# Where the products of one stage wait: four PSUM banks for products, three for turned pairs

## The chip, the cores and the metric

One core of a Trainium2 chip runs the whole program. The metric is device time in microseconds (us), and of several timed runs the median is taken. Engines are called TensorE (PE, matrix products; PEld is its loading of weights), VectorE (DVE), ScalarE (ACT), GpSimd (POOL) and SP, the queue that issues most transfers. PSUM, the memory that TensorE writes its results to, has eight banks here, each of 128 partitions by 512 numbers (f32).

## The reference

There are 100,000 rows of 256 numbers, 25,000 edges sorted by destination, and one weight matrix of four blocks:

```python
cur = x; feats = [x]
for _ in range(3):
    cur = segment_sum(edge_weight[:, None] * cur[src], dst, n_nodes)
    feats.append(cur)
y = concat(feats, axis=1) @ shared_weight + output_bias     # 1024 x 256 weights
out = layernorm(x + y)                                      # over a row's 256 numbers
```

For most rows no edge ends there, so that `x + y` is `x` times one block (with the identity added to it) plus the bias. This dense part is done for all rows. The rows at which edges end get the sum of the other three blocks, called `u`, added before they are normalised.

## The kernel before

**The dense part.** Rows go in units of 512 (195 of them), a unit in two pairs of 256 rows. For a pair p, TensorE turns the rows (`turn_pair`, line 1464, four transposes into one bank), ScalarE copies the turned columns out of PSUM (`copy_xT`, line 1172), TensorE multiplies them by the weights (`multiply_part`, line 1475, eight matmul records a pair), VectorE copies the product out of PSUM and adds the bias (`copy_y`, line 1829), and measures mean and variance (`unit_stats`, line 1835). ScalarE normalises (`normalise`, line 1185), and SP stores the unit. All this runs through the whole program, woven by hand into the stages that handle the edges: a stage's step has eight slots, and each engine's program says in which slot which part stands. Nothing is scheduled at run time; engines wait for one another through semaphores only.

**The last stage** starts at unit 111 (`D_UNIT`), pair 222 (`LAST_PAIR`). Its steps handle eight tiles of 128 rows with edges each, together with four dense units, so one pair a slot. Steps 3 to 19 are the *kept* steps: their tiles' rows have already been normalised and stored; they are gathered back, multiplied by the deviation of their row, `u` is added (`c_restore`, line 2671), and they are measured (line 2676), normalised again (line 1398) and scattered. Steps from 20 on, from unit 179, are *fresh*: there the rows of x are turned and multiplied a second time, in four banks of PSUM (`ps_tail`).

**Deviations.** For a kept step d, TensorE picks the deviations of its rows with short products of 56 columns (`spread_std`, line 1759), 24 a step. They stand in the last four slots of step d - 1, six in each, and go into a bank of `ps_u`. They read a table of marks, which VectorE writes in two halves in the third and fourth slot of that same step (`mark_parts`, line 2476). In the first two slots of step d VectorE multiplies the result by a mask (`pick_std`, line 2638) and sums it.

**Order on TensorE.** In slot k of a step that begins at pair P, TensorE does the first three parts of the product of pair P + k - 1, then turns pair P + k + 1, then does the last part of the product, and in the last four slots six spreads follow. ScalarE in slot k copies the turned pair P + k + 1. VectorE in slot k copies the product of pair P + k - 1.

**What waits for what.** In the last stage, turned pairs take turns in two banks (`ps_xT`, `ps_list`), their copies in three places in SBUF (`xT[0]`, `xT[1]`, `zeros`), and products in two banks (`ps_y`). So a turn waits until the pair two before has been copied by ScalarE, and a product waits until the product two before has been copied by VectorE:

```python
def multiply_part(p, q, rows=P):
    if q == 0:
        ...
        pe.wait_ge(xT_copied, p + 1)
        until(pe, y_copied, p - 1)
```

The first spread of a step waits for both halves of the marks (`parts_hot`) and for the multiplication that last read its bank (`std_picked`); there are two such banks in alternation.

Of the kernel before, what the change touches and what calls it, by code (L numbers as in the profile page):

```python
def gnn_program(nc, x, src, dst, edge_weight, weight, bias, out):
# [8 lines left out]
    N, D = x.shape  # L10
    E = src.shape[0]
    P = 128
# [117 lines left out]
    with ctx:  # L130
# [24 lines left out]
        xT = [sb(f"xT{k}", [P, 2 * D]) for k in range(2)]  # L155
        stats = [sb(f"stats{k}", [P, RPP, 6]) for k in range(STEP)]
# [157 lines left out]
        ps_xT_last = (ps_xT, ps_list)  # L314
        xT_last = (xT[0], xT[1], zeros[:, 0:2 * D])
        cT_last = [cT[k // 2][:, k % 2 * D:(k % 2 + 1) * D] for k in range(4)]
        LAST_PAIR = 2 * D_UNIT
        ps_std = (ps_u[0], ps_u[1])
# [201 lines left out]

        def turned_bank(p):

            return (ps_xT, p) if p < LAST_PAIR else (ps_xT_last[p % 2], p if p == LAST_PAIR else p - 1)

        def columns_of(p):

            if p < LAST_PAIR:
                return xT[p % 2], p - 1
            return xT_last[(p - LAST_PAIR) % 3], p - 1 if p < LAST_PAIR + 2 else p - 2

# [624 lines left out]
        def _(act):  # L1155
# [3 lines left out]
            LAST_PAIRS_AT = {FOUR: {q: q + 1 for q in range(Q)}, STEP: {1: 1, 2: 2, 3: 3, 5: 4, 6: 5, 7: 6}}  # L1159
# [7 lines left out]
            def copy_xT(p, rows=P):  # L1167
                columns, multiplied = columns_of(p)
                act.wait_ge(xT_psum, p + 1)
                until(act, y_psum, multiplied)  # L1170
                view = [t[:, :].rearrange("p (q c) -> p q c", c=P)[:, :, 0:rows] for t in (columns, turned_bank(p)[0])]
                act.copy(view[0], view[1]).then_inc(xT_copied, 1)  # L1172
# [18 lines left out]
            def dense_slot(dense, q):  # L1191
                off, units, turns, before = dense

                def has_rows(i):

                    return i >= -off and (i > -3 or before >= STEP)

                if q in ROWS_AT[units] and ROWS_AT[units][q][0] == -3 and has_rows(-3):
                    u, slot, turn, k = unit_at(off - 3, turns)
                    normalise(u, k, slot, turn, 1)  # L1200
                if off >= D_UNIT:
                    j = LAST_PAIRS_AT[units].get(q)
                    if off == D_UNIT and q == 0:
                        copy_xT(LAST_PAIR)
                    if j is not None and 2 * off + j < 2 * UNITS:
                        copy_xT(2 * off + j)
                elif q in PAIR_AT[units]:
                    copy_xT(2 * off + PAIR_AT[units][q])
                if q in ROOTS_AT[units] and has_rows(ROOTS_AT[units][q]):
                    u, slot, turn, k = unit_at(off + ROOTS_AT[units][q], turns)  # L1210
                    roots(u, k)
                if q in ROWS_AT[units]:
                    i, half = ROWS_AT[units][q]
                    if i > -3 and has_rows(i):
                        u, slot, turn, k = unit_at(off + i, turns)
                        normalise(u, k, slot, turn, half)
# [234 lines left out]
        def _(pe):  # L1451
            pe.wait_ge(identity_ready, 1)

            def turn_pair(p, slot, half, turn, rows=P):

                if half == 0:
                    pe.wait_ge(x_loaded[slot], 16 * turn + 16)
                bank, copied = turned_bank(p)
                until(pe, xT_copied, copied)
                for r in range(2):  # L1460
                    for c in range(KC):
                        at = (2 * half + r) * D + c * P
                        q = r * KC + c
                        last = pe.transpose(bank[:, q * P:q * P + rows], x_ring[slot][0:rows, at:at + P],  # L1464
                                            ident[0:rows, 0:rows])
                last.then_inc(xT_psum, 1)

            def multiply_part(p, q, rows=P):
                if q == 0:
                    if p == 0:  # L1470
                        pe.wait_ge(w0_ready, KC)
                    pe.wait_ge(xT_copied, p + 1)
                    until(pe, y_copied, p - 1)
                r, c = q // KC, q % KC
                last = pe.matmul(ps_y[p % 2][0:rows, r * D:(r + 1) * D], columns_of(p)[0][:, q * P:q * P + rows],  # L1475
# [4 lines left out]
            def dense_slot(dense, q):  # L1480
# [4 lines left out]
                for m in range(units * q, units * q + units):  # L1485
# [4 lines left out]
                    if m % 4 == 3 and LAST_PAIR <= pair + k < 2 * UNITS - 1:  # L1490
                        u, slot, turn, place = unit_at(off + (k + 1) // 2)
                        turn_pair(pair + k + 1, slot, (k + 1) % 2, turn)
# [236 lines left out]
            def turn_d(n, q, d):  # L1729
# [5 lines left out]
                if n < KEPT + G:  # L1735
                    pe.wait_ge(std_picked, picks_before(KEPT_STEPS))
                else:
# [12 lines left out]
            def spread_std(d, q):  # L1750

                if q == 0:
                    pe.wait_ge(parts_hot, 2 * d + 2)
                    pe.wait_ge(std_split, 1 + 4 * splits_before(max(d - 1, 0)))
                    until(pe, std_picked, picks_before(d - 1))
                first, end = kept_window(d)
                cols = RPP * (end - first)
                for m, part in enumerate(std_parts):
                    last = pe.matmul(ps_std[d % 2][:, WCOLS * q:WCOLS * q + cols], part_hot[:, q * P:(q + 1) * P],
# [45 lines left out]
        def _(dve):  # L1805
# [20 lines left out]
            def copy_y(p, u, k, half, rows=P):  # L1826
                dve.wait_ge(y_psum, p + 1)
                until(dve, normed, u - STEP + 1)
                dve.tensor_tensor(y_ring[k][0:rows, half * 2 * D:(half + 1) * 2 * D], ps_y[half][0:rows, :],  # L1829
# [803 lines left out]
            def pick_std(d):  # L2633
# [4 lines left out]
                dve.tensor_tensor(window_view(d, picked_out), window_view(d, ps_std[d % 2][:, 0:Q * WCOLS]),  # L2638
# [167 lines left out]
```

## Time and profile before

| | |
|---|---|
| timed, median of 3 runs | 1546.35 us (1545.07 to 1552.69) |
| profiled execution: span from first to last instruction | 1792.6 us, longer than the timed runs; no other time of it is stated |
| TensorE / VectorE / ScalarE / GpSimd busy | 84% / 67% / 60% / 60% of the span |
| granted TensorE clock, mean | 0.941 |
| moved by the DMA engines | 410.75 MB |

Busy shares are averages over stages that have different limits. "Remote" or "another core or an unknown queue" means that an engine was released by something that the profile does not name; "issue" means that it waited for nothing that the profile shows. Matmuls are pipelined, and the ends of their records are modelled.

### The profile page before, as it was taken

The numbers are of one execution on the slowest core, as the hardware profiler recorded it, in microseconds if no ns is written. First come the engines' busy times: TensorE is split into PE (matmuls) and PEld (weight loads), VectorE is DVE, ScalarE is ACT, GpSimd is POOL, SyncE is SP. The second block draws the span as 40 slices with busy tenths as digits, with TensorE's granted clock in tenths as the row PEclk, the third lists the DMA queues.
The fourth block names the chain that finished last, engine by engine and source line by source line (L and its number), as shares of the span: only waits on it lengthen the run. The fifth ranks groups of instructions, "written<-read, shape, count | busy, mean of one in ns | idle before, by whom it ended". The sixth has DMA issues, their size and how long they took to land. (4 is left out here: it accounts for less than half of the span.)

```text
span 1792.6 us, 30951 instructions
## 1 busy us (share of the span) xinstructions
PE 1502.6 (84%) x7990; PEld 1239.2 (69%) x7990; DVE 1202.8 (67%) x4923; ACT 1083.3 (60%) x2674; POOL 1068.1 (60%) x1047
## 2 busy tenths in 40 slices
PE   7879888889888897679979998998878777778995
PEld 6767777777777775457757876876656666666784
DVE  6756566656565666777655665568879788877664
ACT  5656666656666662237755555656667666666675
POOL 4556656656666653745654777745656656656544
PEclk9999999999999997779999999999899899989997
DMA  7767777767777766348866877788887878877763
GB/s 261 224 213 222 232 219 235 225 213 239 222 231 232 223 215 189 86 151 282 268 221 188 239 218 209 192 245 280 281 271 268 269 254 274 285 254 255 238 223 120
DMA packets 214375, 410.75 MB, mean 229 GB/s; under 512 B 31044, under 2 KB 137533, under 8 KB 214202
## 3 DMA queue, kind: packets, MB, share of 16 engines
q1 hardware_dynamic: 164582, 311.03, 51.9%
q0 software_dynamic: 48624, 97.04, 19.7%
q8 instruction: 67, 1.10, 0.3%
q10 hardware_dynamic: 996, 0.72, 0.2%
q14 instruction: 106, 0.87, 0.2%
HBM read 227.02 MB, written 194.09 MB: 235 GB/s over the span
## 5 line engine op out<-in xcount | busy, mean ns | idle before, releaser
L1475 PE MATMUL ps_y<-w_sb,xT 128*128 128x256 f32 x2680 | 727.9, 401 | 70.1 <-DVE y_ring L1829 50.5
L1475 PEld LDWEIGHTS ps_y<-w_sb,xT 128*128 128x128 f32 x2680 | 500.2, 200 | 138.0 <-issue 54.3
L1829 DVE TENSOR_TENSOR y_ring<-ps_y,bias 128x512 f32<-128x512 f32 x391 | 269.0, 688 | 273.3 <-remote 137.2
L1185 ACT ACTIVATE o_ring<-y_ring,shift,rstd 128x256 f32<-128x256 f32 (+1 forms) x782 | 422.5, 590 | 0.0
L1835 DVE BATCH_NORM_STATS2 stats<-y_ring 128x6 f32<-128x256 f32 (+1 forms) x782 | 291.8, 416 | 4.2
L903 POOL DMA_INDIRECT tails_found<-tail_keys,table_idx x200 | 201.6, 1008 | 147.2 <-issue 60.9
L1172 ACT COPY xT<-ps_xT 128x512 f32<-128x512 f32 x279 | 160.3, 575 | 210.0 <-remote 128.5
L903 POOL DMA_INDIRECT rows_in<-in_x,gather_idx x200 | 200.6, 1003 | 128.7 <-issue 64.0
L903 POOL DMA_INDIRECT rows_in<-out_rows,early_node x160 | 164.6, 1029 | 156.2 <-DVE sums L2671 96.2
L907 POOL DMA_INDIRECT out_rows<-u_out,early_node x173 | 177.7, 1027 | 96.4 <-issue 50.0
L1464 PE MATMUL ps_xT<-ident,x_ring 128*128 128x128 f32 x1228 | 198.6, 287 | 27.1 <-ACT xT L1172 15.9
L1559 PE MATMUL ps_u<-w_sb,cT 128*128 128x256 f32 x788 | 214.9, 397 | 1.1 <-issue 1.1
L1464 PEld LDWEIGHTS ps_xT<-ident,x_ring 128*128 128x128 f32 x1228 | 154.5, 148 | 62.8 <-issue 28.3
L1537 PE MATMUL ps_sum<-rows_in,sels 128*128 128x256 f32 x394 | 126.6, 403 | 80.1 <-ACT rows_in L1236 47.8
L1236 ACT COPY rows_in<-ps_sum 1x256 f32<-1x256 f32 x282 | 99.7, 353 | 136.5 <-remote 72.4
L2059 DVE COPY u_out<-ps_u 128x512 f32<-128x512 f32 x80 | 55.3, 692 | 183.0 <-issue 110.3
L1559 PEld LDWEIGHTS ps_u<-w_sb,cT 128*128 128x128 f32 x788 | 148.0, 198 | 19.6 <-issue 2.2
L1537 PEld LDWEIGHTS ps_sum<-rows_in,sels 128*128 128x128 f32 x394 | 69.2, 192 | 108.9 <-issue 101.9
L1475 PE MATMUL ps_y<-w_sb,zeros 128*128 128x256 f32 x448 | 124.7, 403 | 21.7 <-DVE y_ring L1829 17.6
L1176 ACT ACTIVATE std_all<-mean_var,eps 128x4 f32<-128x4 f32 x196 | 58.4, 298 | 80.2 <-issue 40.3
L1475 PEld LDWEIGHTS ps_y<-w_sb,zeros 128*128 128x128 f32 x448 | 81.3, 201 | 36.4 <-issue 17.7
L1398 ACT ACTIVATE u_out<-sums,cshift,crstd 128x256 f32<-128x256 f32 x173 | 101.6, 590 | 0.0
(352 smaller groups left out, 2301.0 us busy)
## 6 DMA issues: line engine op xcount, KB each, us to landing
x_ring<-in_x SPq DMA_DIRECT2D x195, 512.0 KB
out_rows<-o_ring SPq DMA_DIRECT2D x195, 512.0 KB
c_rows<-sums SPq DMA_DIRECT2D x49, 512.0 KB
u_rows<-u_out SPq DMA_DIRECT2D x49, 512.0 KB
keys_bc<-u_rows SPq DMA_DIRECT2D x21, 512.0 KB
listed<-u_rows SPq DMA_DIRECT2D x14, 512.0 KB
c_list_rows<-sums SPq DMA_DIRECT2D x11, 512.0 KB
u_out<-c_list_rows SPq DMA_DIRECT2D x44, 128.0 KB
```

The source lines that it names most:

```text
L903: pool.indirect_dma_start(dest, None, table, bass.IndirectOffsetOnAxis(ap=index, axis=0), bounds_check=bound, oob_is_err=False).then_inc(s ...
L907: pool.indirect_dma_start(table, bass.IndirectOffsetOnAxis(ap=index, axis=0), source, None, bounds_check=bound, oob_is_err=False).then_inc ...
L1172: act.copy(view[0], view[1]).then_inc(xT_copied, 1)
L1185: last = act.activation(o_ring[slot][0:rows, r * D:(r + 1) * D], y_ring[k][0:rows, r * D:(r + 1) * D], ACT.Identity, bias=shift[k][0:rows, ...
L1236: act.copy(rows_in[row][0:1, :], last_row).then_inc(carry_ready, tiles)
L1398: act.activation(co[q], cy[q], ACT.Identity, bias=cshift[half][:, k:k + 1], scale=crstd[half][:, k:k + 1]).then_inc(cnormed, 1)
L1464: last = pe.transpose(bank[:, q * P:q * P + rows], x_ring[slot][0:rows, at:at + P], ident[0:rows, 0:rows])
L1475: last = pe.matmul(ps_y[p % 2][0:rows, r * D:(r + 1) * D], columns_of(p)[0][:, q * P:q * P + rows], w_sb[:, c, :], start=c == 0, stop=c == ...
L1537: pe.matmul(ps_sum[e // 2 % 2][:, e % 2 * D:(e % 2 + 1) * D], sel[q % G][:, :], rows_in[q][:, :], start=True, stop=True).then_inc(summed, ...
L1559: last = pe.matmul(ps_u[1][:, r * D:(r + 1) * D], cT[j % 2][:, at:at + P], w_sb[:, KC + c, :], start=c == 0, stop=c == KC - 1)
L1829: dve.tensor_tensor(y_ring[k][0:rows, half * 2 * D:(half + 1) * 2 * D], ps_y[half][0:rows, :], bias2[0:rows, :], ALU.add).then_inc(y_copie ...
L1835: last = dve.bn_stats(stats[k][0:rows, r, :], y_ring[k][0:rows, r * D:(r + 1) * D])
```

## The change

In the kept steps, from pair 222 up to pair 352 (`DEEP_END` is 353, five pairs before the first fresh step), products take turns in four banks (`ps_y[0]`, `ps_y[1]`, `ps_sum[0]`, `ps_sum[1]`) and turned pairs in three (`ps_xT`, `ps_list`, `ps_u[1]`). The turned columns have a fourth place in SBUF (`xT_more`). In slot k TensorE now turns pair P + k + 2 and ScalarE copies that pair, one pair further ahead than before. The short products for deviations have one bank (`ps_u[0]`), so the first of a step also waits for the multiplication of the step before. From pair 353 on everything is as before, and the first turn of a fresh step waits for the last use of `ps_u[1]` and `ps_sum`. Which bank and place a pair has, which pair had it before, and in which slot a pair is turned, is written into tables when the program is built.

```diff
+        xT_more = sb("xT_more", [P, 2 * D])
...
-        ps_xT_last = (ps_xT, ps_list)
-        xT_last = (xT[0], xT[1], zeros[:, 0:2 * D])
+        LAST_PAIR = 2 * D_UNIT
+        DEEP_END = 2 * D_OFFS[KEPT_STEPS] - 5
+        y_bank, y_before, turned_in, turned_before, columns_in, columns_before = {}, {}, {}, {}, {}, {}
+        y_user, turned_user, columns_user = {}, {}, {}
+        for pair in range(PAIRS):
+            deep = LAST_PAIR <= pair < DEEP_END
+            bank = (ps_y[0], ps_y[1], ps_sum[0], ps_sum[1])[pair % 4] if deep else ps_y[pair % 2]
+            y_bank[pair], y_before[pair] = bank, y_user.get(id(bank), -1)
+            y_user[id(bank)] = pair
+            if deep:
+                bank = (ps_xT, ps_list, ps_u[1])[pair % 3]
+            else:
+                bank = ps_xT if pair < LAST_PAIR else (ps_xT, ps_list)[pair % 2]
+            turned_in[pair], turned_before[pair] = bank, turned_user.get(id(bank), -1)
+            turned_user[id(bank)] = pair
+            place = pair % 2 if pair < LAST_PAIR else 2 + (pair - LAST_PAIR) % 4
+            place = (0, 1, 0, 1, 2, 3)[place]
+            columns_in[pair], columns_before[pair] = (xT[0], xT[1], zeros[:, 0:2 * D], xT_more)[place], columns_user.get(place, -1)
+            columns_user[place] = pair
+        turns_at = {}
+        for pair in range(LAST_PAIR, DEEP_END):
+            turns_at[pair] = (pair + 2,) if pair > LAST_PAIR else (pair + 1, pair + 2)
+        turns_at[DEEP_END - 1] = (DEEP_END,) if DEEP_END - 1 > LAST_PAIR else ()
+        for pair in range(DEEP_END - 2, 2 * UNITS - 1):
+            turns_at[pair] = tuple(t for t in (pair + 1,) if all(t not in turns_at[j] for j in range(LAST_PAIR, pair)))
+        LAST_SUM_PAIR = max(pair for pair in y_bank if y_bank[pair] in ps_sum)
+        LAST_U_PAIR = max(pair for pair in turned_in if turned_in[pair] is ps_u[1])
...
-        ps_std = (ps_u[0], ps_u[1])
+        ps_std = ps_u[0]
...
             def copy_xT(p, rows=P):
-                columns, multiplied = columns_of(p)
                 act.wait_ge(xT_psum, p + 1)
-                until(act, y_psum, multiplied)
+                until(act, y_psum, columns_before[p] + 1)
...
                 if off >= D_UNIT:
-                    j = LAST_PAIRS_AT[units].get(q)
                     if off == D_UNIT and q == 0:
                         copy_xT(LAST_PAIR)
-                    if j is not None and 2 * off + j < 2 * UNITS:
-                        copy_xT(2 * off + j)
+                    for p in turns_at.get(2 * off + q, ()):
+                        copy_xT(p)
...
-                bank, copied = turned_bank(p)
-                until(pe, xT_copied, copied)
+                bank = turned_in[p]
+                until(pe, xT_copied, turned_before[p] + 1)
...
                     pe.wait_ge(xT_copied, p + 1)
-                    until(pe, y_copied, p - 1)
+                    until(pe, y_copied, y_before[p] + 1)
...
-                    if m % 4 == 3 and LAST_PAIR <= pair + k < 2 * UNITS - 1:
-                        u, slot, turn, place = unit_at(off + (k + 1) // 2)
-                        turn_pair(pair + k + 1, slot, (k + 1) % 2, turn)
+                    if m % 4 == 3:
+                        for p in turns_at.get(pair + k, ()):
+                            u, slot, turn, place = unit_at(p // 2)
+                            turn_pair(p, slot, p % 2, turn)
...
                 if n < KEPT + G:
                     pe.wait_ge(std_picked, picks_before(KEPT_STEPS))
+                    pe.wait_ge(xT_copied, LAST_U_PAIR + 1)
+                    pe.wait_ge(y_copied, LAST_SUM_PAIR + 1)
...
-                    until(pe, std_picked, picks_before(d - 1))
+                    until(pe, std_picked, picks_before(d))
...
-                    last = pe.matmul(ps_std[d % 2][:, WCOLS * q:WCOLS * q + cols], part_hot[:, q * P:(q + 1) * P],
+                    last = pe.matmul(ps_std[:, WCOLS * q:WCOLS * q + cols], part_hot[:, q * P:(q + 1) * P],
```

## Rows read from the trace of the kernel before

**Rows 1.** The page: head, and the chain that ended last by engine.

```profile
span 1792.6 us, 30951 instructions
...
PE 19%; DVE 14%; issue 6%; another core or an unknown queue 5%; ACT 1%; DMA 1%; POOL 1%; DVEq 0%; POOLq 0%; ACTq 0%
```

**Rows 2.** Stretch of the kept steps: length, busy PE, PEld, DVE, ACT, POOL, clock, DMA.

```profile
1205.00:1640.00 435.00, 345.00 (x1969) 278.75 (x1967) 354.78 (x1338) 280.67 (x616) 264.03 (x256) 0.93 0.82 271
```

**Rows 3.** Line 2638: how often, duration min/median/max in ns, first and last start.

```profile
L2638 DVE TENSOR_TENSOR sels<-ps_u,matches x17: 614/615/618, 1199.0 to 1621.8; 128x448 f32<-128x448 f32 x17
```

**Rows 4.** Groups of DVE, 1199 to 1622 us: busy, mean ns, idle before, released by.

```profile
L1829 DVE TENSOR_TENSOR y_ring<-ps_y,bias 128x512 f32<-128x512 f32 x129 | 88.6, 687 | 74.5 <-remote 54.5 <-PE ps_y L1475 12.7 <-issue 7.1
...
L2671 DVE SCALAR_TENSOR_TENSOR sums<-rows_in,row_std,keys_bc 128x256 f32<-128x256 f32 x63 | 29.4, 466 | 0.5 <-issue 0.4
```

**Rows 5.** Timeline of DVE, one step: start us, length us, instruction, idle before.

```profile
1377.36 0.69 DVE L1829 TENSOR_TENSOR y_ring<-ps_y,bias 128x512 f32<-128x512 f32 x1 [0.51 <-remote]
1377.97 0.61 DVE L2638 TENSOR_TENSOR sels<-ps_u,matches 128x448 f32<-128x448 f32 x1
...
1386.96 0.48 DVE L2476 TENSOR_SCALAR fixed_parts<-src_f,part_number 128x512 bf16<-128x512 uint8 x1
...
1391.43 0.69 DVE L1829 TENSOR_TENSOR y_ring<-ps_y,bias 128x512 f32<-128x512 f32 x1
...
1396.58 0.69 DVE L1829 TENSOR_TENSOR y_ring<-ps_y,bias 128x512 f32<-128x512 f32 x1
```

**Rows 6.** Timeline of PE in the same step, one slot.

```profile
1387.50 0.33 PE L1759 MATMUL ps_u<-passes_out,fixed_parts 128*128 128x56 bf16 x6 [1.22 <-DVE fixed_parts L2476]
1387.66 1.54 PE L1475 MATMUL ps_y<-w_sb,xT 128*128 128x256 f32 x6
1389.04 0.60 PE L1464 MATMUL ps_xT<-ident,x_ring 128*128 128x128 f32 x4
1389.48 0.60 PE L1475 MATMUL ps_y<-w_sb,xT 128*128 128x256 f32 x2
...
1390.07 1.54 PE L1475 MATMUL ps_y<-w_sb,xT 128*128 128x256 f32 x6
```

**Rows 7.** Timeline of PE before one long wait of DVE.

```profile
1334.86 0.33 PE L1759 MATMUL ps_u<-passes_out,fixed_parts 128*128 128x56 bf16 x6 [1.19 <-issue]
...
1336.84 0.60 PE L1475 MATMUL ps_y<-w_sb,zeros 128*128 128x256 f32 x2
...
1340.23 0.22 PE L1759 MATMUL ps_u<-passes_out,fixed_parts 128*128 128x56 bf16 x2 [0.28 <-issue]
```

**Rows 8.** Timeline of DVE: the first, one, and the last of eight long waits.

```profile
1239.35 0.69 DVE L1829 TENSOR_TENSOR y_ring<-ps_y,bias 128x512 f32<-128x512 f32 x1 [4.25 <-remote]
...
1343.14 0.69 DVE L1829 TENSOR_TENSOR y_ring<-ps_y,bias 128x512 f32<-128x512 f32 x1 [4.26 <-remote]
...
1589.35 0.69 DVE L1829 TENSOR_TENSOR y_ring<-ps_y,bias 128x512 f32<-128x512 f32 x1 [4.29 <-remote]
```

**Rows 9.** Short stretches: a packed step, a wait, what follows it, another wait.

```profile
1377.40:1399.00 21.60, 18.56 (x115) 14.84 (x115) 21.38 (x81) 16.00 (x37) 13.63 (x14) 1.00 0.87 290
1338.88:1343.14 4.26, 1.29 (x13) 0.93 (x11) 0.01 (x1) 0.04 (x1) 2.59 (x3) 1.00 0.97 292
1343.90:1350.50 6.60, 6.52 (x23) 5.25 (x24) 6.30 (x25) 5.37 (x13) 3.05 (x3) 0.53 0.51 153
...
1585.10:1589.30 4.20, 1.17 (x11) 0.78 (x9) 0.00 (x0) 0.00 (x0) 2.54 (x3) 0.96 0.97 344
```

**Rows 10.** Timeline of PE after the wait, one slot.

```profile
1343.98 2.90 PE L1475 MATMUL ps_y<-w_sb,xT 128*128 128x256 f32 x6 [3.53 <-DVE y_ring L1829]
...
1348.68 2.21 PE L1475 MATMUL ps_y<-w_sb,zeros 128*128 128x256 f32 x6
```

**Rows 11.** Waits, 1205 to 1640 us: total us, times, longest us.

```profile
PE ps_y L1475 <- DVE y_ring L1829: 51.7, 33, 5.2
...
PE ps_u L1759 <- DVE fixed_parts L2476: 10.9, 8, 2.6
```

More of the change, by code:

```diff
@@ L311, in gnn_program @@
         ps_tail = ps_u + ps_sum
-        ps_xT_last = (ps_xT, ps_list)
-        xT_last = (xT[0], xT[1], zeros[:, 0:2 * D])
+        LAST_PAIR = 2 * D_UNIT
[23 more added lines that the diff above has]
+            turns_at[pair] = tuple(t for t in (pair + 1,) if all(t not in turns_at[j] for j in range(LAST_PAIR, pair)))
+        assert sorted(t for ts in turns_at.values() for t in ts) == list(range(LAST_PAIR + 1, 2 * UNITS))
+        LAST_SUM_PAIR = max(pair for pair in y_bank if y_bank[pair] in ps_sum)
+        LAST_U_PAIR = max(pair for pair in turned_in if turned_in[pair] is ps_u[1])
         cT_last = [cT[k // 2][:, k % 2 * D:(k % 2 + 1) * D] for k in range(4)]
-        LAST_PAIR = 2 * D_UNIT
-        ps_std = (ps_u[0], ps_u[1])
+        ps_std = ps_u[0]
         ps_early = ps_sum[1][:, 0:G * WCOLS]
@@ L519, in gnn_program @@
         tail_rows = [ap[UNITS * UROWS:N, :].rearrange("(p r) d -> p (r d)", r=TAIL_RPP) for ap in (x, out)]
[L521 to L529, printed above, removed]
         def list_count(m, groups):
@@ L1158, in _ @@
                        PAIR: {0: 0, 2: 1, 4: 2, 6: 3}, 1: {0: 0, 4: 1}}
-            LAST_PAIRS_AT = {FOUR: {q: q + 1 for q in range(Q)}, STEP: {1: 1, 2: 2, 3: 3, 5: 4, 6: 5, 7: 6}}
             ROOTS_AT = {FOUR: {1: -1, 3: 0, 5: 1, 7: 2}, STEP: {2: -1, 4: 0, 7: 1}, PAIR: {2: -1, 6: 0}, 1: {4: -1}}
@@ L1167, in copy_xT @@
             def copy_xT(p, rows=P):
-                columns, multiplied = columns_of(p)
                 act.wait_ge(xT_psum, p + 1)
-                until(act, y_psum, multiplied)
-                view = [t[:, :].rearrange("p (q c) -> p q c", c=P)[:, :, 0:rows] for t in (columns, turned_bank(p)[0])]
+                until(act, y_psum, columns_before[p] + 1)
+                view = [t[:, :].rearrange("p (q c) -> p q c", c=P)[:, :, 0:rows] for t in (columns_in[p], turned_in[p])]
                 act.copy(view[0], view[1]).then_inc(xT_copied, 1)
@@ L1472, in multiply_part @@
                     pe.wait_ge(xT_copied, p + 1)
-                    until(pe, y_copied, p - 1)
+                    until(pe, y_copied, y_before[p] + 1)
                 r, c = q // KC, q % KC
-                last = pe.matmul(ps_y[p % 2][0:rows, r * D:(r + 1) * D], columns_of(p)[0][:, q * P:q * P + rows],
+                last = pe.matmul(y_bank[p][0:rows, r * D:(r + 1) * D], columns_in[p][:, q * P:q * P + rows],
                                  w_sb[:, c, :], start=c == 0, stop=c == KC - 1)
@@ L1828, in copy_y @@
                 until(dve, normed, u - STEP + 1)
-                dve.tensor_tensor(y_ring[k][0:rows, half * 2 * D:(half + 1) * 2 * D], ps_y[half][0:rows, :],
+                dve.tensor_tensor(y_ring[k][0:rows, half * 2 * D:(half + 1) * 2 * D], y_bank[p][0:rows, :],
                                   bias2[0:rows, :], ALU.add).then_inc(y_copied, 1)
@@ L2637, in pick_std @@
                 dve.wait_ge(cols_hot, 2 + picks_before(d) + 1)
-                dve.tensor_tensor(window_view(d, picked_out), window_view(d, ps_std[d % 2][:, 0:Q * WCOLS]),
+                dve.tensor_tensor(window_view(d, picked_out), window_view(d, ps_std[:, 0:Q * WCOLS]),
                                   col_hot[:, :, 0:RPP * (end - first)], ALU.mult).then_inc(std_picked, 1)
```

## The prediction, made before the change was run

> **What bounds the kernel now.** I read the page first, then the stretch of the kept steps alone, then one undisturbed step and one disturbed step on VectorE and TensorE.
>
> The page gives a span of 1792.6 us, and a chain in which no engine has the lion's share: 11% of it is "issue" and "another core or an unknown queue", that is, time for which the profile names no work [rows 1]. The timed runs have a median of 1546.35 us. So the profiled execution is 246.3 us longer than a timed one; the page states no time for it beside its span. 11% of 1792.6 is 197 us. Keep these two numbers in mind: most of what the profiled execution has too much is of the size of the time that the chain can't explain.
>
> The change touches the kept steps. Their stretch runs from about 1205 to 1640 us [rows 2]: in 435 us VectorE (DVE) is busy 354.8 us, TensorE (PE) 345.0, ScalarE 280.7, GpSimd 264.0, and the DMA engines have a share of 0.82. VectorE multiplies the window of deviations once a step, 17 times from 1199.0 to 1621.8 us [rows 3]; 422.8 us over 16 intervals is 26.4 us a step. In the same 16 steps VectorE sits idle 74.5 us before the copy that takes a product out of PSUM (line 1829), and next to nowhere else [rows 4]: 4.7 us a step. Without them a step is 26.4 - 4.7 = 21.7 us of VectorE work, packed.
>
> One step shows this packed state: copies of neighbouring pairs stand 19.2 us apart over seven pairs (1377.36 to 1396.58), 2.75 us each [rows 5], and over that stretch VectorE is busy 21.38 of 21.60 us [rows 9]. TensorE in the same step: 1.38 us of products, 0.44 of transposes, 0.43 of products, 0.16 of spreads, so 2.41 us for a pair in the four slots that have spreads (1387.66 to 1390.07) and 2.25 in the others [rows 6]. A step of it is 4 x 2.41 + 4 x 2.25 = 18.6 us. **So undisturbed, VectorE sets the pace, and TensorE has 3.1 us to spare in a step.**
>
> The disturbed steps: eight times VectorE waits 4.24 to 4.32 us before a copy, the first until 1239.35, the last until 1589.35 [rows 8]. In the one until 1343.14 TensorE's records say that the product had been done at 1336.84 + 0.60 = 1337.44, and that it went on with two pairs' worth up to 1340.45 [rows 7]; VectorE, though, was let go only at 1343.14, and by nothing that the profile names ("remote"). Over the next 6.6 us the granted clock was 0.53, so nearly throughout the lower of the two levels, 1.2 GHz [rows 9], and a pair with its spreads took 1348.68 - 1343.98 = 4.70 us [rows 10].
>
> **The change part by part.**
>
> *Four banks for products instead of two.* It adds no instruction. A product of pair p waited for the copy of p - 2, now for that of p - 4. What it removes is TensorE's waiting on VectorE, 51.7 us in 33 waits [rows 11], of an engine that isn't the pace. For VectorE it can only remove the idle time before line 1829. In an undisturbed step that is at most 21.60 - 21.38 = 0.22 us, 3.5 us over 16 steps. The upper bound is all of it, 74.5 us; the lower is nothing. By names, 12.7 us were released by a product and 54.5 by "remote" [rows 4].
>
> *Turns two pairs ahead, three banks, four places for turned columns.* The same turns and copies, one slot earlier. ScalarE's copy for pair p + 2 stands in the slot where that for p + 1 stood and waits for the turn in the same slot of TensorE, so no engine waits on a later one than before. ScalarE is busy 281 of 435 us [rows 2] and has room. At the stage's start one turn (0.44 us) and one copy come forward, and at the end they are saved. SP issues loads at most a pair earlier, behind the same stores; nothing in this stretch waits for a load. I take nothing for all of it.
>
> *One bank for deviations.* The first spread of a step now waits also for the step's own multiplication out of that bank. That starts at 1377.97 and ends at 1378.58, while the spread starts at 1387.50 [rows 5, 6]. It is hidden behind the wait for the marks (line 2476), whose second half ends at 1386.96 + 0.48 = 1387.44, and it would cost at most those 0.6 us if that cover went. Nothing.
>
> *What the change leaves.* This same wait for the marks. TensorE may not pass the first spread, in the fifth slot of a step, before VectorE has marked in its fourth. So once in every step TensorE is pulled back to one pair ahead, whatever banks it has. It waited there already: eight waits of 10.9 us in all, up to 2.6 [rows 11]. In the changed kernel the 3.1 us that TensorE saves will collect at this place. And of the disturbed step shown, the wait of VectorE falls on the first product behind this very spread (1334.86, then the product that ends at 1337.44) [rows 7], where TensorE has no lead yet. I take the eight long waits to be of this kind: 8 x 4.27 = 34.2 us that four banks don't cover. The other 74.5 - 34.2 = 40.3 us they can.
>
> *The sum.* Against the profiled span: 1792.6 less 0 to 40.3 us. I expect the next profile's span near 1755. Against the timed runs it hangs on one question: do the long waits happen there too? The profiled execution is 246 us too long; if the kept steps run packed in a timed one, they give 16.5 x 4.7 = 77 us of it, which is just their share by length (435 / 1792.6 x 246 = 60 us) and a little more. And no engine's work explains why a product that was done at 1337.44 is seen at 1343.1. I therefore hold most of these waits to belong to the profiled execution. Then the timed kernel is paced by VectorE in this stage already, and the gain is that of an undisturbed step: 3.5 us, less about 1 us for a lower clock now and then. **1546.35 - 2.5 = 1544 us.**
>
> The Trainium skill, NOTIFIC — Programmer's Manual, section "When the ring fills", names stalling the producer as one of three things that a trace ring can do when it is full. No run here shows which one applies; it would fit a span that is longer under the profiler.
>
> **The rivals.**
>
> *The long waits are real (faster).* For it: they show in a stretch where the DMA share is 0.97 in both long waits shown, against 0.87 in the packed one [rows 9]; a busy DMA is no effect of the profiler alone. Against it: the 246 us. Then 40.3 us go, 1546 - 40 = 1506 us; were the ones behind the spread covered as well, 74.5 go, 1472 us.
>
> *TensorE's waiting collects and its clock falls (slower).* Place: the first spread of a step. TensorE now waits there in one piece for what it earlier waited in small pieces, up to 3.1 us. After the recorded wait of 3.53 us the granted clock was 0.53 [rows 9, 10]. The price: VectorE needs the first product behind the spread at 1391.43 and has it at 1390.08, 1.35 us early [rows 5, 6]. At the low clock that pair takes 4.70 instead of 2.41 us, 0.94 us too late; of the 6.6 us of low clock 1.9 are left for the next pair, which adds 0.94 less the 0.16 by which a VectorE slot of 2.57 exceeds 2.41: 1.7 us a step. Low clock also costs TensorE some 3.3 us of work, so the next wait is gone and it can hit every second step: 8 x 0.94 to 8 x 1.7, 7.5 to 14 us, 1554 to 1560; every step would be 27 us. It decides as soon as the wait at the spread is long enough to lower the clock in more than a few steps. Against it: the wait of 1.22 us at the spread of the packed step left the clock at 1.00 [rows 6, 9].
>
> The Trainium skill, TensorE: Matmul & The Clock Gate, section "A second HAM failure mode: psum-queue depth-cycling", describes just this: cycling through PSUM banks leaves TensorE idle in small pieces, and the clock swings between its levels. By it the loss would be the price above; the trace agrees in so far as the low clock shown follows 3.53 us in which TensorE has no record [rows 10].
>
> *The DMA engines are the bound (no change).* At 21.7 us a step the stretch's 271 GB/s would be 271 x 26.4 / 21.7 = 330 GB/s; the busiest stretch shown has 344 at a share of 0.97, the packed one 290 at 0.87 [rows 2, 9]. If so, no bank helps: 1546 us.
>
> **How the numbers follow.** A measurement of this kernel can tell about 0.5%, 7.7 us, from no change. VectorE paces already: 0.44, 1541 to 1549, point 1544. DMA bound: 0.10, the same times. Long waits real: 0.26, 1472 to 1530 about 1506. Clock falls: 0.14, 1552 to 1573. What I have not seen, a late wait in the hand-over at the stage's ends: 0.06, slower. So faster 0.26, same 0.54, slower 0.20. The likeliest case's own range is 1541 to 1549. The range that leaves out no more than 2 in 10 runs from 1504, just below the real-waits case, to 1561, the clock case at every second step.
>
> **What would show it.** In the next profile: products writing ps_sum, VectorE's idle time before its copy down from 74.5 to 35 to 45 us with waits of over 4 us left behind the first spread; TensorE's wait on the marks up from 10.9 us to 30 or more; the kept steps nearer 24 than 26.4 us; a packed step still 21.7 us. Clock: granted share below 0.93 in this stretch speaks for the slower case. I am wrong if the timed median falls by tens of us, which would make the waits real, or if a packed step shortens, which would mean that VectorE's work was not the pace.

## The result, and the profile after

The changed kernel takes 1550.66 us (median of 20 runs, 1548.35 to 1555.9), the kernel before 1548.62 us in the same rounds (20 runs, 1544.93 to 1552.69). The ratio is 1.0019, interval 1.0010 to 1.0028; it isn't the quotient of the two medians, which is 1.0013. So the kernel is slower by 1.5 to 4.3 us, within the 0.5% that was called no change, but on the other side of it than the forecast of 1544.0, which was counted down from 1546.35, the median of the first three runs.

The page of the changed kernel (span, busy shares, chain by engine) answers to [rows 1]:

```profile
span 1553.7 us, 30950 instructions
...
PE 1423.4 (92%) x7990; PEld 1219.7 (79%) x7990; DVE 1206.0 (78%) x4923; ACT 1076.9 (69%) x2674; POOL 1070.8 (69%) x1047
...
PE 22%; DVE 17%; issue 6%; DMA 2%; ACT 1%; DVEq 0%; POOLq 0%; POOL 0%; ACTq 0%
```

"Another core or an unknown queue" has left the chain, and the span is 239 us shorter than that of [rows 1]. That is no work of the change: the timed runs did not move so. Its stretch of kept steps, from the first to the last multiplication of the window (line 2654 now, [rows 2, 3] before):

```profile
1049.40:1399.10 349.70, 308.15 (x1929) 262.32 (x1928) 343.57 (x1302) 270.69 (x598) 253.65 (x243) 0.97 0.96 326
```

VectorE is busy 343.57 of 349.70 us, and before its copies out of PSUM (now line 1845; groups of VectorE in this stretch, busy and mean ns, then idle) little is left of the 74.5 us of [rows 4]:

```profile
L1845 DVE TENSOR_TENSOR y_ring<-ps_y,bias 128x512 f32<-128x512 f32 x65 | 44.4, 684 | 2.3 <-issue 2.3
L1845 DVE TENSOR_TENSOR y_ring<-ps_sum,bias 128x512 f32<-128x512 f32 x64 | 43.8, 684 | 1.9 <-PE ps_sum L1488 1.7
```

If the profile of before is taken at its word, the change removed 70 us, and the timed runs contradict it. So the first question is what the kernel before looks like in another profiled execution.

### The profile page after: what moved, and what is told of

The parts are those of the page before. It is cut to its first block and busy times, and to the rows that moved or that the text cites. A ratio compares the mean times of both kernels' runs of the same rounds, so it can differ in the third digit from the quotient of the medians.

```text
span 1553.7 us, 30950 instructions
## 1 busy us (share of the span) xinstructions
PE 1423.4 (92%) x7990; PEld 1219.7 (79%) x7990; DVE 1206.0 (78%) x4923; ACT 1076.9 (69%) x2674; POOL 1070.8 (69%) x1047
## 5 line engine op out<-in xcount | busy, mean ns | idle before, releaser
L1488 PE MATMUL ps_y<-w_sb,xT 128*128 128x256 f32 (+1 forms) x1928 | 506.1, 392 | 11.8 <-DVE y_ring L1845 9.2
L1488 PEld LDWEIGHTS ps_y<-w_sb,xT 128*128 128x128 f32 (+1 forms) x1928 | 356.0, 197 | 54.0 <-issue 7.7
L1845 DVE TENSOR_TENSOR y_ring<-ps_y,bias 128x512 f32<-128x512 f32 (+1 forms) x325 | 224.0, 689 | 141.2 <-PE ps_y L1488 127.9
L1573 PE MATMUL ps_u<-w_sb,cT 128*128 128x256 f32 x788 | 206.2, 384 | 0.0
L1477 PE MATMUL ps_xT<-ident,x_ring 128*128 128x128 f32 x1140 | 178.1, 280 | 15.2 <-ACT xT L1186 9.0
L1186 ACT COPY xT<-ps_xT 128x512 f32<-128x512 f32 x254 | 145.0, 571 | 58.0 <-PE ps_xT L1477 57.9
L1477 PEld LDWEIGHTS ps_xT<-ident,x_ring 128*128 128x128 f32 x1140 | 139.8, 144 | 40.0 <-ACT xT L1186 12.5
L1488 PE MATMUL ps_sum<-w_sb,xT 128*128 128x256 f32 x528 | 143.8, 403 | 0.0
L1488 PEld LDWEIGHTS ps_sum<-w_sb,xT 128*128 128x128 f32 x528 | 97.6, 200 | 9.7
L1237 ACT ACTIVATE sign_out<-first_keys,source_key 128x197 bf16<-128x197 f32 x200 | 90.6, 453 | 0.0
```

The costliest lines, as they stand in the source:

```text
L1488: last = pe.matmul(y_bank[p][0:rows, r * D:(r + 1) * D], columns_in[p][:, q * P:q * P + rows], w_sb[:, c, :], start=c == 0, stop=c == KC - 1)
L1573: last = pe.matmul(ps_u[1][:, r * D:(r + 1) * D], cT[j % 2][:, at:at + P], w_sb[:, KC + c, :], start=c == 0, stop=c == KC - 1)
```

## The experiments

Two measures are used. One is the timed ratio to the kernel before, with its 95% interval. The other is finer: two stretches of the profile, the last 15 kept steps (from the second to the last multiplication of the window) and what lies behind them up to the end of the span. Between two profiles of one kernel they repeat to 0.1 us (before) or 1.3 us (after), while the stages in front of them shift the start by up to 6.5 us (the second multiplication starts at 1063.82 to 1070.34 us). The table at the end adds two short pieces in front of them.

**1. The kernel before, profiled twice more** (no edit).

> The kernel before, unchanged, profiled once more. Theory A (VectorE paces the kept steps; the waits of over 4 us belonged to the profiled execution of 1792.6 us): where the profiled span comes out near the timed 1549 us, VectorE's idle time before its copy in the kept steps is under 10 us instead of 74.5, a step is 21.6 to 22 us, and TensorE's waiting is spread over many small pieces. Rival B (the waits are the kernel's own and four banks removed them): at a span near 1550 us they are still there, a step is over 24 us, and the 246 us that the first profile had too much came from other stages.

> The kernel before once more, for a third profile. In the second one VectorE waited 1.58 us at the first kept step for a load (next_f, in front of the marks) and 0.65 us for a product behind the first spread; the profiles of the changed kernels show 0 to 0.5 us for the load. If that load's wait is the kernel's, it is there again at 1 us or more, and the change gains it; if it is chance, it lies anywhere from 0 to 1.6 us. In both cases: span 1543 to 1552 us, 15 kept steps 326.5 to 327.5 us, 153.6 us behind the last multiplication of the window, and no wait of VectorE of over 4 us.

The spans are 1549.5 and 1546.4 us (times of these executions 1551.43 and 1548.3). The second and the last multiplication in the third profile, and the windows between them, columns as in [rows 2]:

```profile
1065.95 0.61 DVE L2638 TENSOR_TENSOR sels<-ps_u,matches 128x448 f32<-128x448 f32 x1
1392.76 0.62 DVE L2638 TENSOR_TENSOR sels<-ps_u,matches 128x448 f32<-128x448 f32 x1
```

```profile
1065.95:1392.76 326.81, 289.29 (x1801) 232.25 (x1800) 322.77 (x1228) 255.71 (x569) 247.11 (x237) 1.00 0.96 329
```

15 steps in 326.8 us, 21.8 us a step, VectorE busy 98.8%, the clock at its full level, the DMA engines at 0.96. In the other profile it is 326.83 us as well. The waits of VectorE (total us, times, longest) in these 15 steps:

```profile
DVE sums L2671 <- issue: 0.5, 2, 0.4
```

Not one wait for a product. The eight waits of over 4 us [rows 8] were of that one execution, whose 246 us too much nothing in the kernel explains. The wait of 1.58 us for a load in the first step of the second profile was not in the third and is 0 to 0.8 us in the profiles of the other kernels, so I take it for chance and no gain of the change.

**2. Each half of the change alone.** Four banks for products; turns and deviations as before (two of the lines, against the kernel before):

```diff
+            bank = (ps_y[0], ps_y[1], ps_sum[0], ps_sum[1])[pair % 4] if deep else ps_y[pair % 2]
...
+        turns_at = {pair: (pair + 1,) for pair in range(LAST_PAIR, 2 * UNITS - 1)}
```

> The changed kernel with the turns as they were (one pair ahead, two banks, three places) and two banks for deviations: four banks for products alone. Both theories of the pace expect no gain. For the loss of 0.19%: if it comes from TensorE's waiting that collects at the first spread of a step and lowers its clock, it stays here (ratio 1.001 to 1.003, waits of 3 us and more at the spread, low clock after them). If it comes from the turns (one more turn in the stage's first slot, loads asked for earlier) it is gone: 1.000.

And turns two pairs ahead, three banks for them, one for deviations; products in two banks (against the changed kernel, as are the edits from here on, but for the lightened kernel before):

```diff
-            bank = (ps_y[0], ps_y[1], ps_sum[0], ps_sum[1])[pair % 4] if deep else ps_y[pair % 2]
+            bank = ps_y[pair % 2]
```

> The changed kernel with two banks for products: turns two pairs ahead over three banks and one bank for deviations alone. If the loss comes from the collected wait and the clock, it is gone (1.000), and the waits at the spread are under 2 us. If it comes from the turns or from the one bank for deviations, it stays (1.001 to 1.003).

Timed: banks alone 1.0006 (0.9995 to 1.0017), turns alone 1.0001 (0.9991 to 1.0012). Both intervals hold no change, and with four banks alone the waits of 3 us and more, which would have been the sign of the collecting, did not come (2.6 us at most). What tells the kernels apart is where TensorE waits in the same 15 steps (total us, times, longest). The kernel before:

```profile
PE ps_u L1759 <- DVE fixed_parts L2476: 18.9, 15, 1.6
PE ps_y L1475 <- ACT xT L1172: 9.8, 19, 0.7
PE ps_y L1475 <- ACT zeros L1172: 5.3, 10, 0.7
PE ps_y L1475 <- DVE y_ring L1829: 2.0, 6, 0.7
```

Banks alone:

```profile
PE ps_u L1763 <- DVE fixed_parts L2480: 27.1, 15, 2.6
PE ps_sum L1477 <- ACT xT L1175: 10.0, 19, 0.7
PE ps_sum L1477 <- ACT zeros L1175: 4.9, 9, 0.7
```

Turns alone:

```profile
PE ps_u L1773 <- DVE fixed_parts L2490: 19.2, 15, 1.6
PE ps_y L1487 <- DVE y_ring L1843: 14.7, 34, 0.9
```

Both, the changed kernel:

```profile
PE ps_u L1775 <- DVE fixed_parts L2492: 41.3, 15, 4.1
```

TensorE's spare time is 34 to 42 us in all four. Before, it holds back for ScalarE's turned columns; with banks alone it still does; with turns alone it holds back for VectorE's copies instead. Only with both is nothing left to hold it before the wait for the marks at the first spread of a step, and there all of it collects: 2.8 us a step, up to 4.1.

**3. Less work for VectorE, in both kernels.** Here both measurements of variance in the kept steps read 64 of 256 numbers, so these two kernels leave out part of the computation:

```diff
-                    last = dve.bn_stats(stats[k][0:rows, r, :], y_ring[k][0:rows, r * D:(r + 1) * D])
+                    n_cols = 64 if LAST_PAIR <= p < 353 else D
+                    last = dve.bn_stats(stats[k][0:rows, r, :], y_ring[k][0:rows, r * D:r * D + n_cols])
...
-                dve.bn_stats(cstats[q][:, :], cy[q]).then_inc(cstats_ready, 1)
+                dve.bn_stats(cstats[q][:, :], cy[q][:, 0:64] if n < KEPT else cy[q]).then_inc(cstats_ready, 1)
```

> The kernel before with less VectorE work in the kept steps: mean and variance are taken from the first 64 of a row's 256 numbers there (lines 1835 and 2676, for the pairs 222 to 352 and the kept tiles), so the output isn't the reference's. That takes about 0.2 us from each of 24 instructions a step, 4.8 of 21.7 us. If VectorE alone is the pace, the next bound is TensorE with 18.6 us a step and 16 steps get 45 to 50 us shorter, ratio 0.970. If the DMA engines stand close behind (share 0.95 at 327 GB/s in the kept steps, at most 344 seen), a step can fall to 20.7 us at best, 16 us in all, ratio 0.990 or more. If the DMA engines are the bound already, 1.000.

> The changed kernel with the same less work on VectorE (mean and variance from 64 of 256 numbers in the kept steps; the output isn't the reference's). Where VectorE isn't the pace any more, four banks could show their use: by the theory that TensorE and VectorE wait for each other by turns it is faster than the lightened kernel before by 1% or more. By the theory that the DMA engines come next, the two are alike within 0.3%.

Timed: before so lightened 0.9960 (0.9946 to 0.9974), the changed kernel so lightened 0.9948 (0.9932 to 0.9965). The 15 steps of the lightened kernel before:

```profile
1065.66:1380.10 314.44, 285.31 (x1801) 236.97 (x1800) 260.61 (x1228) 254.02 (x566) 241.37 (x232) 0.99 0.96 342
```

VectorE's busy time falls by 62 us (322.77 to 260.61), the stretch by 12.4. So VectorE did set the pace, but the next bound stands 4% behind it. In these steps VectorE now waits for ScalarE, and ScalarE for stores of rows to land (total us, times, longest); neither wait is there in the kernel before:

```profile
DVE sums L2672 <- ACT u_out L1398: 16.9, 19, 3.0
ACT u_out L1398 <- DMA out_rows<-u_out,early_node: 47.0, 37, 4.1
```

The DMA engines' share is 0.96, now at 342 instead of 329 GB/s, so I take the bound to be them; no run takes load off them alone. The timed gain of 4.0 to 8.4 us (0.9946 to 0.9974) is less than these 12.4 us: behind the last multiplication there are now 159.0 us instead of 153.6, so 5.3 us of it are lost again there. Four banks and earlier turns have no clear gain even here (313.08 against 314.44 us; the intervals overlap).

**4. The changed kernel again, and with its wait filled.** The first without an edit:

> The changed kernel unchanged, beside the one with filler on the same chip: 1.001 to 1.003, with waits of 3 us and more before the first spread of some steps and a low clock after them, as in its first profile. If it is at 1.000 here, the loss isn't the kernel's.

1550.76 us (12 runs), ratio 1.0019 (1.0008 to 1.0031): the loss is real. Now 14 products of 64 columns, whose result nobody reads, stand before the first spread of each kept step, behind its wait for the bank (which moves up for them) and ahead of its wait for the marks:

```diff
+                    until(pe, std_picked, picks_before(d))
+                    if d > E_STEPS:
+                        for k in range(14):
+                            pe.matmul(ps_std[:, Q * WCOLS:2 * D], ident[:, :], w_sb[:, 0, 0:2 * D - Q * WCOLS], start=True, stop=True)
                     pe.wait_ge(parts_hot, 2 * d + 2)
                     pe.wait_ge(std_split, 1 + 4 * splits_before(max(d - 1, 0)))
-                    until(pe, std_picked, picks_before(d))
```

> The changed kernel with 14 products of 64 columns ahead of the first spread of each kept step, into columns of the deviations' bank that nobody reads: about 1.5 us of TensorE work in the place of as much waiting. If the loss of 2 to 3 us comes from the wait that collects there and the low clock that follows, no wait there is over 2.6 us, the clock stays at 1.00 and the time is that of before: 1.000 (0.999 to 1.001). If the loss has another cause (the hand-overs, the one bank, loads asked for earlier), it stays at 1.002, or grows, since TensorE has more to do.

> The filler alone once more, since its profile (327.4 us for 15 kept steps, 154.6 us behind them) would make it 1.0006 to 1.001 of before and its 12 runs gave 1.0028. Theory of two terms: with these runs the ratio comes down to 1.0005 to 1.0015, and the 1.0028 held noise. Rival (the filler products cost VectorE's or TensorE's time that one profile doesn't show, or the change costs in another stage): 1.002 to 1.004 again.

What they fill, first in the changed kernel. In its first profile six stretches of the 15 steps have the lower level of the clock; columns as in [rows 9]:

```profile
1101.90:1105.30 3.40, 3.40 (x17) 2.66 (x16) 3.37 (x15) 3.40 (x9) 2.79 (x3) 0.51 0.89 338
1142.90:1149.70 6.80, 5.74 (x26) 4.64 (x27) 5.79 (x23) 5.89 (x14) 5.27 (x6) 0.50 0.95 317
1190.70:1194.10 3.40, 3.40 (x17) 2.66 (x16) 3.37 (x15) 3.34 (x8) 2.56 (x3) 0.50 0.84 301
1255.50:1258.90 3.40, 3.40 (x17) 2.66 (x16) 3.37 (x14) 3.40 (x9) 2.48 (x4) 0.51 0.95 358
1320.40:1323.80 3.40, 3.37 (x14) 2.73 (x15) 3.32 (x15) 2.96 (x7) 2.48 (x4) 0.50 0.92 328
1364.80:1368.20 3.40, 3.40 (x13) 2.76 (x11) 3.32 (x18) 2.92 (x6) 2.79 (x3) 0.50 0.88 320
```

The second of them on TensorE, and then on VectorE:

```profile
1140.23 0.60 PE L1488 MATMUL ps_y<-w_sb,xT_more 128*128 128x256 f32 x2
1143.96 0.46 PE L1775 MATMUL ps_u<-passes_out,fixed_parts 128*128 128x56 bf16 x6 [3.14 <-DVE fixed_parts L2492]
1144.25 2.91 PE L1488 MATMUL ps_sum<-w_sb,xT 128*128 128x256 f32 x6
```

```profile
1148.90 0.69 DVE L1845 TENSOR_TENSOR y_ring<-ps_sum,bias 128x512 f32<-128x512 f32 x1 [0.92 <-PE ps_sum L1488]
```

TensorE stands 3.14 us at the spread, its clock is at the lower level, six products take 2.91 instead of 1.54 us, and VectorE starts a copy 4.9 us after the spread began, having waited 0.92 us for the product: [rows 6, 10] once more. The other five are 3.4 us long, and behind them VectorE waits at most 0.28 us.

That the low clock costs the time can be read from the starts of VectorE's instructions, each set against its counterpart in the third profile of before. In the two profiles of the changed kernel (six low stretches in either) the 15 steps are 2.9 and 1.6 us longer. Of this, 2.4 and 1.1 us stand before seven copies of a product, each inside a low stretch or at most 2.3 us behind its end. In the same profiles two and three waits of over 3 us at the spread were not followed by the low clock, and behind those no copy is late. Part of the loss counts as busy time (323.75 against 322.77 us), though the instructions by themselves take no longer (415.4 and 415.7 us added up, 415.9 before): neighbours overlap by some 0.08 us at these copies, and a late start uses up the overlap before it shows as idle time.

With the filler TensorE's waits at the marks are 2.9 us in all instead of 41.3 (second run of it; the filler takes TensorE 2.4 us a step, not 1.5), and the 15 steps take 327.34 and 326.79 us instead of 329.69 and 328.40: within 0.5 us of before. In the first run the clock fell once, in the second not at all. The timed ratio does not follow: 1.0028 (1.0015 to 1.0040), outside the 0.999 to 1.001 that was expected, then 1.0011 (1.0002 to 1.0020). Three places are left where these kernels differ from the one before. At the stage's start, in front of the first multiplication, VectorE waits 0.44 to 0.49 us longer in every kernel with the earlier turns (third profile of before, then the changed kernel). The reason stands on TensorE: a second turn in the first slot, 0.44 us, ahead of the last part of the product (changed kernel, second fence):

```profile
1045.12 0.69 DVE L1829 TENSOR_TENSOR y_ring<-ps_y,bias 128x512 f32<-128x512 f32 x1 [1.81 <-issue]
1048.79 0.69 DVE L1845 TENSOR_TENSOR y_ring<-ps_y,bias 128x512 f32<-128x512 f32 x1 [2.26 <-issue]
```

```profile
1047.22 0.60 PE L1477 MATMUL ps_list<-ident,x_ring 128*128 128x128 f32 x4
1047.66 0.60 PE L1477 MATMUL ps_u<-ident,x_ring 128*128 128x128 f32 x4
1048.10 0.60 PE L1488 MATMUL ps_y<-w_sb,xT 128*128 128x256 f32 x2
```

In the first kept step the filler itself is a loss: the first two multiplications stand 21.7 us apart, in the changed kernel 20.0, in the third profile of before 20.2. And behind the last multiplication there are 154.6 and 154.7 us in both profiles, as in the changed kernel's two (154.6, 154.7), while before and both halves have 153.6 to 153.7.

**5. The return to two banks.** Timeline of TensorE there, the changed kernel (second product of one pair, first of the next):

```profile
1405.30 0.60 PE L1488 MATMUL ps_y<-w_sb,xT_more 128*128 128x256 f32 x2
1407.75 1.61 PE L1488 MATMUL ps_y<-w_sb,xT 128*128 128x256 f32 x6 [1.85 <-ACT xT L1186]
```

and of ScalarE:

```profile
1406.44 0.30 ACT L1404 ACTIVATE cstd<-cmv,eps 128x4 f32<-128x4 f32 x1 [2.03 <-DVE cmv L2695]
...
1407.14 0.56 ACT L1186 COPY xT<-ps_xT 128x512 f32<-128x512 f32 x1
```

Around pair 353 one slot has no turn, and the copy of the next turned pair stands on ScalarE behind an instruction that waits 2.03 us for VectorE. In the second profile of before that wait is 2.04 us too, but TensorE comes later and waits 0.56 us. Then, after the last multiplication of the window (second line: right behind that wait; third line: fresh steps):

```profile
1399.10:1413.10 14.00, 11.71 (x53) 9.15 (x52) 13.85 (x56) 11.46 (x27) 10.64 (x12) 0.88 0.98 353
1409.10:1412.50 3.40, 3.40 (x11) 2.85 (x10) 3.37 (x15) 3.40 (x9) 2.79 (x3) 0.51 1.00 364
...
1429.00:1489.00 60.00, 60.00 (x334) 52.48 (x334) 43.74 (x175) 45.28 (x107) 41.90 (x42) 1.00 0.88 294
```

The same 14 us of before, third profile:

```profile
1392.80:1406.80 14.00, 12.57 (x65) 9.71 (x65) 13.85 (x56) 11.87 (x28) 10.64 (x12) 1.00 0.98 342
```

VectorE loses nothing in these 14 us, but TensorE does, and in the fresh steps TensorE is busy 60 of 60 us: there it sets the pace, and what it has lost stays lost. How much of this is the wait and how much the low clock behind it, no run tells. To try the place, the return is put a step earlier, where VectorE still paces; then with the filler, and with the filler from the second kept step on:

```diff
-        DEEP_END = 2 * D_OFFS[KEPT_STEPS] - 5
+        DEEP_END = 2 * D_OFFS[KEPT_STEPS] - 13
```

```diff
-                    if d > E_STEPS:
+                    if d > E_STEPS + 1:
```

> The changed kernel, with the return to two banks and to turns one pair ahead one kept step (eight pairs) earlier. In the three kernels with both parts of the change the stretch from the last multiplication of the window (line 2654 of the changed kernel) to the end of the span is 154.6 to 154.7 us, in the kernel before and in those with one part 153.6 to 153.7; it holds a wait of 1.85 us of TensorE before a product, behind ScalarE's copy of turned columns, and low clock right after. Theory of two terms (the return costs 1.0 us where it now stands, behind the kept steps, because TensorE comes to it with a longer lead; the collected waits at the first spread cost the rest): the stretch is 153.6 to 153.8 us again, the low clock still strikes five times or so in the kept steps, total 1.0010 to 1.0015 of before. Rival (the 1.0 us is the banks' order or the waits of the first fresh turn, not the lead at the return): the stretch stays at 154.6 and the total at 1.0019.

> The same earlier return, and the 14 filler products of 64 columns before the first spread of each kept step as well. Theory of two terms: both losses are gone; 15 kept steps take 327 us, the stretch behind the last multiplication of the window 153.7 us, total 0.9995 to 1.0008 of before. Rival (the change loses time somewhere that neither term names, as the 1.0028 of the filler alone speaks for): the profile's two stretches are as short as before and the total is still 1.002 or more.

> Earlier return and filler as in the run before, but no filler in the first kept step. There the filler found TensorE without a lead: VectorE waited 1.40 to 1.59 us for the product behind the spread, in the changed kernel without filler not at all. Theory of terms: this wait goes, 15 kept steps stay at 327 us and the stretch behind the last multiplication of the window at 153.7, so the stage is 1 to 2 us shorter than with the filler everywhere: total 0.9985 to 1.0003 of before. Rival (the change costs something that neither stretch names): 1.0008 or more again.

All of it beside one another, in us against the third profile of before, by profile (wait at the stage's start, 1.81; first step, 20.2; 15 steps, 326.81; behind the last multiplication, 153.6; the sum is of unrounded parts), and timed:

| kernel | start | first step | 15 steps | behind | sum | timed (interval, us of 1549) |
|---|---|---|---|---|---|---|
| changed, two profiles | +0.45, +0.44 | -0.3, -0.2 | +2.9, +1.6 | +1.0, +1.0 | +4.1, +2.8 | +2.9 (1.5 to 4.3), +2.9 (1.2 to 4.8) |
| banks alone | 0.0 | +0.4 | +0.3 | 0.0 | +0.8 | +0.9 (-0.8 to 2.6) |
| turns alone | +0.45 | 0.0 | +0.3 | 0.0 | +0.7 | +0.2 (-1.4 to 1.9) |
| filler, two runs | +0.49, +0.49 | +1.4, +1.4 | +0.5, 0.0 | +1.0, +1.0 | +3.5, +2.9 | +4.3 (2.3 to 6.2), +1.7 (0.3 to 3.1) |
| earlier return | +0.45 | +0.4 | +2.2 | 0.0 | +3.1 | +1.1 (-0.5 to 2.6) |
| earlier return, filler | +0.49 | +1.4 | +0.2 | 0.0 | +2.1 | +1.2 (-0.3 to 2.8) |
| the same, filler from the second step | +0.49 | -0.2 | +0.6 | 0.0 | +0.9 | +1.1 (-0.9 to 3.1) |

The stretches moved as the two terms said: the earlier return takes the 1.0 us away and leaves the low clock (seven falls), the filler takes the low clock away but for one fall each in two of its four runs (0.3 us) and leaves the 1.0 us, and each has gone with both. A third term, the 0.44 to 0.49 us at the start, stays in all of them. Every sum lies in its timed interval but that of the earlier return, which has a chance wait of 0.4 us for a load in its first step; there the ratio, 1.0007 (0.9997 to 1.0017), came out below the 1.0010 to 1.0015 expected. The ratio with return and filler is 1.0008 (0.9998 to 1.0018), that of the last kernel 1.0007 (0.9994 to 1.0020), not within the 1.0003 expected at most; the last interval does not by itself tell no loss from the whole of it, so the split of the loss rests on the profiles. No version beat the kernel before.

## Why the prediction was wrong

*Undisturbed, VectorE sets the pace at 21.7 us, TensorE has 3.1 us to spare:* right for the pace, 21.8 us. To spare are 2.4 us a step before (36.0 us of waits in 15 steps) and 2.8 after.

*The long waits belong to the profiled execution:* right, and shown by two further profiles. The next span near 1755 was wrong: I moved the disturbance over to the next profiled execution, and it was not there.

*Four banks gain 0.22 us a step, 3.5 us:* **this step failed.** I took the 0.22 us by which VectorE's busy time falls short of a packed step [rows 9] for waiting on products. In the undisturbed profile no wait of VectorE is for a product; what is left are seams between instructions, 4.0 us in 15 steps, that no bank closes. The gain was zero. What I set against it, 1 us for the clock, for which I had no row, was too small: the 15 steps are 1.6 to 2.9 us longer, 1.1 to 2.4 of it before copies that the low clock made late. And the turns, for which I took nothing, cost 0.45 us at the stage's start, of which the first step gives about 0.25 back, and 1.0 us at the return. By the profiles the sum is a loss of 2.8 to 4.1 us and not a gain of 2.5.

*Turns two pairs ahead cost and bring nothing:* **this failed too**, though little shows of it where they stand alone (1.0001). I had seen that one turn of 0.44 us comes forward at the start, but set it off against the end; VectorE waits for it, 2.26 instead of 1.81 us, and at the end nothing is saved. Together with the banks the earlier turns let the spare time collect. I read TensorE's waits from the disturbed execution, where 51.7 us of them were for VectorE's copies [rows 11]. Undisturbed, 15.1 us were for ScalarE's turned columns and 2.0 for the copies. Four banks alone could not collect them.

*The spare time collects at the marks:* right, 41.3 us where I had asked for 30 or more. *One bank for deviations is free:* nothing in the waits speaks against it.

*The rival of the falling clock*, to which I gave 0.14, has the mechanism that happened, with its price too high: 1550.66 lies below its 1552 to 1573 as it lies above the 1541 to 1549 of the likeliest case. I had 0.94 to 1.7 us a hit, eight hits. There were six in 15 steps, together 1.1 to 2.4 us of late copies, so 0.2 to 0.4 us each. The price came from low clock of 6.6 us [rows 9]; eleven of the twelve in the two profiles last 3.4 us, and the one of 6.8 us gave the 0.92 us wait that the working had (0.94). The sign that I set for it, a granted share below 0.93, did not come: 0.97 in the stretch.

*A late wait at the stage's end*, 0.06, happened too, 1.0 us; by the waits it is the collecting once more, at the one place behind which TensorE is the bound. That it is gone with the earlier return bears this out.

The Trainium skill, TensorE: Matmul & The Clock Gate, section "A second HAM failure mode: psum-queue depth-cycling", puts the swinging clock down to frequent small idle pieces from cycling through banks. The trace differs: the kernel before has many small pieces (35 waits of up to 0.7 us and 15 of up to 1.6 in 15 steps) at a clock of 1.00, the changed one has 15 waits of up to 4.1 us at 0.96 to 0.97. More banks and earlier turns together joined the pieces.

Open: what disturbed the first profiled execution; and the split of the loss in the timed runs, whose intervals are as wide as its parts.

## What to carry to other kernels

When a profile is far longer than the timed runs, profile again before costing anything from its waits: one more look would have shown that nothing waited for a product. A deeper buffer in front of an engine that isn't the bound saved nothing here; it moved its spare time to the next wait, and with every buffer deep it stood there in one piece, which cost TensorE its clock six times in 15 steps. Look at the start of the stage: work that is put ahead of its first product is waited for once. Look last at the end of the stage: a loss that the bound hides for 15 steps is paid when the next stage's bound is the engine that lost it.

## What was not expected of the hardware

One execution under the profiler had a span 246 us longer than a timed run, with waits of VectorE of 4.3 us after the product that it waited for was done by TensorE's records; the spans of the 13 profiled since, of this kernel and its variants, lie 1.7 to 2.0 us under the time of their own execution. And the length of one wait does not tell whether the clock falls. In the 15 steps of the changed kernel it fell at six of the eight waits of over 3 us in the first profile, and at five of the eight and one of 2.7 us in the second; at the return it fell behind 1.85 us, with banks alone once behind a wait of 1.9 us, and with the filler twice with no wait of over 1.0 us in those steps. With turns alone, whose waits at the marks stay below 1.7 us, it is at its full level over the 15 steps:

```profile
1064.69:1391.75 327.06, 291.26 (x1798) 231.75 (x1796) 322.99 (x1229) 255.85 (x569) 246.94 (x237) 1.00 0.96 328
```
